# Moving a 128-wide iota, step comparisons and a running sum into a PSUM bank of their own

## The chip, the cores and the metric

The kernel runs on all 8 cores of one Trainium2 chip. Each core computes one batch entry (512 tokens of width 512) and shares nothing with the others. The metric is the device time of the slowest core in microseconds. The profile is that of one execution; its rows are those of its slowest core, core 3.

## The reference, cut to what matters

```python
def ffn(x, Wq, keys, e_down, e_up):          # 4 heads, 4096 experts, top 8 per head
    q1, q2 = split((x @ Wq).reshape(b, t, 4, 2, 64))
    s1, i1 = top_k(q1 @ keys[:, :, 0].T, 8)   # over 128 keys
    s2, i2 = top_k(q2 @ keys[:, :, 1].T, 8)
    score, best = top_k(s1[..., None] + s2[..., None, :], 8)
    expert = (i1 * 128 + i2)[best]
    hidden = silu(x . e_down[expert]) * relu(score)
    return sum(hidden * e_up[expert])
x = x + 0.5 * ffn(layernorm(x))
x = x + attn(layernorm(x))    # x @ W_b_rank @ W_b_state, six butterfly levels, @ W_c_rank @ W_c_model, + D * x
x = x + 0.5 * ffn(layernorm(x))
```

(The `ffn` above is abridged from the reference; all is fp32.)

## The kernel before, in words

**The work.** The 512 tokens are four tiles of 128. `STAGES` = 2 runs the expert layer twice, with the attention branch between. For tiles 1 to 3 (`ND` = 3, 384 columns, `DT`) all 4096 experts are computed densely, 128 at a time (`STEPS` = 32): a *down block* (`down`, L1050) multiplies weights by the transposed tokens into a PSUM bank, ScalarE applies Silu (`silu`, L559), gates multiply it, and an *up block* (`up`, L1065) accumulates over all 32 steps into O[:, 0..2]. fp32 products are made of three fp32r matmuls, of high and low parts: so a down block is 12 matmuls and an up block 9. ScalarE rounds the high parts (`weights_high` L503, `hidden_high` L576), GpSimd or VectorE subtract for the low parts (`weights_low` L381 and L870, `hidden_low` L390 and L855). For tile 0 the 32 chosen experts of each token, and one more shared row, are gathered (`gather` L398, `PICKS` = 33): VectorE takes the inner product with the normalised tokens (`project` L822), ScalarE its Silu and weight (`pick_hidden` L550), VectorE adds the weighted row (`add` L833).

**The gates.** In a down stage VectorE compares the picks with an iota: `eq` against the 32 steps (L806), `gated1` = eq times score (L812), `hot2` against 128 places (L817), in 12 batches of eight rows (`one_hots` L788). ScalarE places `gated1` (`place_values` L539), TensorE multiplies 16 matmuls into two banks of O (`gates` L1036), ScalarE copies the later steps' gates to `hid` (L537) and VectorE multiplies the earlier steps (`gates_mult` L861). Batches come at the down steps 8, 9, 11, 13, 15, 16, 18, 20, 22, 23, 25, 27 (`GATES_AT`). Between these VectorE carries out the ten parts of the top-k merge of the next tiles (`merge` L735). Steps gated later wait in `tmp`, five deep (`NTMP`), and are multiplied by GpSimd (`gate` L438) or, from step 23, by VectorE (`gate` L849). The Silu of step i waits for the gate of step i-5.

**Memory.** PSUM has eight banks: O[:, 0..3] and B[:, 0..3]. Down block i writes B[:, i % 4], and waits for the Silu of step i-4 (L1057). O[:, 3] holds small products of the attention matrices (`state_matrix`, L570 and L1086) in the up stage. From pick 8 (`DOWN_PICKS`), in the up stage, `project` reads the normalised tokens from `xs_p` = B[:, 2] and `add` sums in `acc_p` = B[:, 3]; before that both use SBUF (`xs0`, `acc`). The iotas, `eq` and everything else of the gates are in SBUF.

**The order.** Each engine runs one hand-written list in order, with semaphore waits. The last four down steps (`AHEAD_AT` = 28) carry the first four hidden roundings of the up stage, and picks 4 to 7: each step VectorE runs `gate`, `weights_low`, `add`, `project` (L937 to L941). Then ScalarE does the pick 7, copies `xs0` to `xs_p` (L619) and rounds hidden blocks 4 and 5. GpSimd's list per down step (L478 to L486) is: low weights six steps ahead, gates, gathers, one butterfly level (`butterfly` L411, four multiplies and an add on 64 x 32, stage 0 only) where the step is in `FLY_AT` (11, 15, 19, 23, 27), then a hidden low part. Weights are loaded in pairs by SyncE (L327), two pairs deep; a load waits for the low parts of both blocks of the pair before.

## Time and profile before

| | |
|---|---|
| median of 3 runs | 447.06 us (444.77 to 448.47) |
| the profiled execution | 445.99 us |
| its span on core 3, the slowest | 444.4 us |
| its other cores | 435.9 to 440.0 us |
| busy on core 3: PE, DVE, ACT, POOL | 391.3, 358.1, 229.4, 248.9 us |

The span is from the first to the last instruction; the profiled execution's own time is 1.6 us more. TensorE is PE, VectorE DVE, ScalarE ACT, GpSimd POOL, SyncE SP. "Idle before" a row is how long the engine had nothing to do, with what ended it. On core 3 the head ends at 37.8 us, the down stage of stage 0 at 147.8, its up stage at 227.5; the branch and second top-k end at 266.7, the second down stage at 363.1, the second up stage at the end.

### The profile page before, as it was taken

To read this page: it belongs to the slowest core of one execution; us is meant where nothing else is said; L and a number is where in the kernel's file an instruction comes from. 1 tells how busy PE (TensorE), PEld (TensorE's weight loads), DVE (VectorE), ACT (ScalarE), POOL (GpSimd) and SP (SyncE) were. 2 spreads that over 40 slices of the span, in tenths; PEclk is the share of its full clock that TensorE was granted. 3 is DMA by queue.
4 is the path that set the end of the run, shared out by engine and by line. 5 is a ranking of instruction groups with operands and counts; after the bars stand their busy time and mean duration, and the time that the engine had idled before them with its cause. 6 is when DMAs were issued, how large, how long until landed. Compare 5 with 4: busy or idle time off the path is not lost.

```text
span 444.4 us, 8563 instructions; the slowest of 8 cores (435.9 to 444.4 us)
## 1 busy us (share of the span) xinstructions
PE 391.3 (88%) x2173; PEld 348.9 (79%) x2173; DVE 358.1 (81%) x841; ACT 229.4 (52%) x573; POOL 248.9 (56%) x243
## 2 busy tenths in 40 slices
PE   5798949969799779999889889799999996989887
PEld 5798949969799558777667889799999994757765
DVE  3579967999467988999986689759745598999995
ACT  2333437647545555656642313467776655565561
POOL 2766733599959969889621100002324255989872
PEclk9698979989989989999999999889999999999999
DMA  7306680655445424556560123805553532444542
GB/s 210 114 1 196 188 274 8 189 173 140 159 143 161 123 65 147 186 152 171 173 239 3 47 97 98 268 18 192 201 175 115 177 119 63 133 119 138 168 145 96
DMA packets 30065, 62.02 MB, mean 140 GB/s; under 512 B 9846, under 2 KB 10486, under 8 KB 30016
## 3 DMA queue, kind: packets, MB, share of 16 engines
q1 hardware_dynamic: 20512, 54.05, 37.8%
q0 software_dynamic: 9504, 7.41, 6.3%
q8 instruction: 19, 0.31, 0.3%
q14 instruction: 30, 0.25, 0.2%
HBM read 79.21 MB, written 9.44 MB: 199 GB/s over the span
## 4 chain that ended last, share of the span: by engine, by line
PE 34%; DVE 17%; issue 15%; DMA 13%; POOL 11%; ACT 8%; DVEq 1%; ACTq 0%; POOLq 0%; SPq 0%
PE B L999 20%; PE O L1047 7%; DMA rows<-experts,idx 6%; DMA raw<-weights 5%; DVE w L876 5%; PE O L999 4%; DVE B L846 4%; POOL w L387 3%; DVE rows L830 3%; POOL hs L394 2%; ACT hot L547 2%; ACT w L509 2%; POOL rows L408 2%; POOL fw L422 2%; DMA hid<-query_weights 2%
## 5 line engine op out<-in xcount | busy, mean ns | idle before, releaser
L999 PE MATMUL O<-w,hs 128*128 128x512 f32 x576 | 139.3, 397 | 18.3 <-POOL hs L394 11.6
L999 PEld LDWEIGHTS O<-w,hs 128*128 128x128 f32 x576 | 107.0, 190 | 49.6 <-issue 28.1
L999 PE MATMUL B<-xT,w 128*128 128x384 f32 x768 | 143.4, 343 | 0.0
L999 PEld LDWEIGHTS B<-xT,w 128*128 128x128 f32 x768 | 136.2, 193 | 0.0
L408 POOL DMA_INDIRECT rows<-experts,idx x64 | 80.3, 1254 | 56.9 <-DVE share L776 37.4
L509 ACT CAST w<-raw 128x512 fp32r<-128x512 f32 x128 | 78.5, 618 | 21.8 <-DMA raw<-weights 21.3
L387 POOL TENSOR_TENSOR w<-raw,w 128x512 fp32r<-128x512 f32 x36 | 48.9, 1371 | 47.8 <-ACT w L509 47.5
L1047 PE MATMUL O<-hot 128*128 128x128 f32 x384 | 53.6, 299 | 17.8 <-ACT hot L547 16.8
L1047 PEld LDWEIGHTS O<-hot 128*128 128x128 f32 x384 | 51.2, 212 | 20.9 <-issue 20.9
L394 POOL TENSOR_TENSOR hs<-hid,hs 128x384 fp32r<-128x384 f32 x56 | 59.7, 1069 | 14.0 <-ACT hs L586 12.8
L876 DVE TENSOR_TENSOR w<-raw,w 128x512 fp32r<-128x512 f32 x60 | 64.3, 1072 | 1.1 <-ACT w L509 1.1
L547 ACT COPY hot<-gated 32x256 f32<-32x256 f32 x96 | 38.8, 404 | 12.1 <-DVE gated L812 11.2
L868 DVE TENSOR_TENSOR hid<-hid,O 128x288 f32<-128x288 f32 (+2 forms) x24 | 16.3, 680 | 34.2 <-ACT hid L567 27.4
L554 ACT ACTIVATE hval<-hval 128x1 f32<-128x1 f32 x66 | 13.4, 204 | 57.2 <-DVE rows L830 57.2
L445 POOL TENSOR_TENSOR hid<-hid,tmp 128x128 f32<-128x128 f32 (+1 forms) x28 | 19.4, 713 | 37.2 <-ACT hid L537 33.8
L846 DVE SCALAR_TENSOR_TENSOR B<-rows,hval,B 128x512 f32<-128x512 f32 x48 | 35.7, 743 | 0.0
L830 DVE SCALAR_TENSOR_TENSOR rows<-rows,B 128x512 f32<-128x512 f32 x50 | 33.8, 676 | 2.2 <-DMA rows<-experts,idx 2.2
L999 PE MATMUL B<-xT,wq 128*128 128x256 f32 x192 | 27.0, 304 | 6.4 <-DVE xT L685 6.4
L586 ACT CAST hs<-hid 128x384 fp32r<-128x384 f32 x64 | 32.0, 503 | 0.2 <-issue 0.2
L999 PEld LDWEIGHTS B<-xT,wq 128*128 128x128 f32 x192 | 26.0, 211 | 7.8 <-issue 7.8
L817 DVE TENSOR_TENSOR hot<-iota,pick 128x1024 f32<-128x1024 f32 x24 | 31.6, 1318 | 0.0
L565 ACT ACTIVATE tmp<-B 128x384 f32<-128x384 f32 (+2 forms) x46 | 18.0, 392 | 21.9 <-PE B L999 13.7
(100 smaller groups left out, 406.0 us busy)
## 6 DMA issues: line engine op xcount, KB each, us to landing
raw<-weights SPq DMA_DIRECT2D x64, 512.0 KB, 4.1
lows<-w SPq DMA_DIRECT2D x16, 512.0 KB, 5.9
w<-lows SPq DMA_DIRECT2D x16, 512.0 KB, 5.6
xres<-x SPq DMA_DIRECT2D x4, 256.0 KB, 5.9
hid<-query_weights SPq DMA_DIRECT2D x2, 512.0 KB, 8.7
rows<-last_expert POOLq DMA_DIRECT2D x2, 512.0 KB, 4.4
rows<-experts,idx POOLq DMA_INDIRECT x64, 4.1
y<-xres SPq DMA_DIRECT2D x4, 256.0 KB, 2.0
```

What stands on the lines that cost most here:

```text
L387: pool.tensor_tensor(slot[:, L, :], raw[:, n // 2 % NR, n % 2, :], slot[:, H, :].bitcast(F32), ALU.subtract).then_inc(split_pool, 1)
L394: pool.tensor_tensor(slot[:, L, :], hid[:, u, :], slot[:, H, :].bitcast(F32), ALU.subtract).then_inc(hid_low_pool, 1)
L408: pool.indirect_dma_start(slot, None, experts_d, bass.IndirectOffsetOnAxis(ap=idx[:, k - 1:k], axis=0), bounds_check=last_expert, oob_is_e ...
L509: act.copy(w[:, n % NW, H, :], raw[:, p % NR, n % 2, :]).then_inc(w_high, 1)
L547: ins = act.copy(hot1[rows_of, n % 2, q, :, :], gated1[rows_of, n % 2, :, :])
L586: act.copy(hs[:, u % NH, H, :], hid[:, u, :]).then_inc(hid_high, 1)
L817: dve.tensor_tensor(hot2[:, n % 2, :, :], iota2[:].unsqueeze(1).to_broadcast([P, GB, P]), picks[:, 1, :].unsqueeze(2).to_broadcast([P, GB, ...
L830: dve.scalar_tensor_tensor(out=down_row, in0=down_row, scalar=1.0, in1=xs_row, op0=ALU.mult, op1=ALU.mult, accum_out=hval[:, 0, k:k + 1]). ...
L846: dve.scalar_tensor_tensor(out=sum_out, in0=up_row, scalar=hval[:, 2, k:k + 1], in1=sum_in, op0=ALU.mult, op1=ALU.add).then_inc(added, 1)
L876: dve.tensor_tensor(slot[:, L, :], raw[:, n // 2 % NR, n % 2, :], slot[:, H, :].bitcast(F32), ALU.subtract).then_inc(split_dve, 1)
L999: ins = pe.matmul(out, lhs(a), rhs(b), start=first and k == 0, stop=last and k == 2)
L1047: ins = pe.matmul(out[:, g, :], hot2[:, n % 2, g, :], hot1[:, n % 2, :, g, :], start=True, stop=True)
```

## The change

The iota of 128 is copied to B[:, 3] at the first batch of each stage, and the comparisons `eq` and `hot2` read it there; `eq` lies there too. The iota of 32 is gone from GpSimd. Down blocks rotate over B[:, 0..2], so block i waits for the Silu of i-3. From pick 4 `add` sums in B[:, 3] and `project` reads `xs_p`, which is now O[:, 3]; ScalarE copies it at step 28 ahead of that step's Silu, after a wait for all 12 gate products of the stage. The small attention products go to B[:, 0]. The five butterfly levels run at the down steps 9, 12, 15, 18, 21. ScalarE rounds hidden blocks 4 and 5 ahead of pick 7.

```diff
@@ -46,6 +46,7 @@
...
 NROW = 5
+DOWN_BANKS = 3
 GATES_AT = [8 + n * 7 // 4 for n in range(BATCHES)]
...
@@ -120,7 +121,6 @@
...
         hot2 = sb("hot2", [P, 2, GB, P])
-        eq = sb("eq", [P, GB, STEPS])
         gated1 = sb("gated1", [P, 2, GB, STEPS])
...
@@ -145,7 +145,6 @@
...
         stat = sb("stat", [P, NT, 12])
-        iota1 = sb("iota1", [P, STEPS])
         iota2 = sb("iota2", [P, P])
...
@@ -174,7 +173,10 @@
...
 
-        xs_p, acc_p = B[:, 2, :], B[:, 3, :]
+        xs_p, acc_p = O[:, ND, :], B[:, DOWN_BANKS, :]
+
+        iota_p = B[:, DOWN_BANKS, 0:P]
+        eq = B[:, DOWN_BANKS, P:P + GB * STEPS].rearrange("p (g i) -> p g i", g=GB)
 
...
@@ -204,6 +206,7 @@
...
         eq_done = sem("eq_done")
+        iota_up = sem("iota_up")
         value_done = sem("value_done")
...
@@ -251,7 +254,7 @@
...
         HEAD_LEVELS = 1
-        FLY_AT = [11 + 4 * lvl for lvl in range(LEVELS - HEAD_LEVELS)]
+        FLY_AT = [9 + 3 * lvl for lvl in range(LEVELS - HEAD_LEVELS)]
         MATRIX_AT = [4, 11, 18]
...
@@ -459,8 +462,6 @@
...
             query_weights_low(2)
-            pool.iota(iota1[:], pattern=[[1, STEPS]], base=0, channel_multiplier=0,
-                      allow_small_or_imprecise_dtypes=True).then_inc(const_c, 1)
             pool.iota(iota2[:], pattern=[[1, P]], base=0, channel_multiplier=0,
...
@@ -468,7 +469,7 @@
...
             pool.memset(rows[:], 0.0).then_inc(const_c, 1)
-            pool.wait_ge(const_c, 8)
+            pool.wait_ge(const_c, 7)
             for lvl in range(HEAD_LEVELS):
...
@@ -562,15 +563,15 @@
...
                         act.wait_ge(*gated(s, i - NTMP))
-                    first = act.activation(tmp[:, i % NTMP, 0:a * P], B[:, i % 4, 0:a * P], ACT.Silu)
+                    first = act.activation(tmp[:, i % NTMP, 0:a * P], B[:, i % DOWN_BANKS, 0:a * P], ACT.Silu)
                 if a < ND:
-                    first = act.activation(hid[:, i, a * P:], B[:, i % 4, a * P:DT], ACT.Silu)
+                    first = act.activation(hid[:, i, a * P:], B[:, i % DOWN_BANKS, a * P:DT], ACT.Silu)
                 first.then_inc(silu_done, 1)
...
                 act.wait_ge(m_mm, k + 1)
-                to, of = ((fw[:, 3, :], O[0:RANK, ND, 0:RANK]), (fw[:, 2, :], O[0:RANK, ND, 0:RANK]), (M[:], O[0:RANK, ND, :]))[k]
+                to, of = ((fw[:, 3, :], B[0:RANK, 0, 0:RANK]), (fw[:, 2, :], B[0:RANK, 0, 0:RANK]), (M[:], B[0:RANK, 0, :]))[k]
                 act.copy(to, of).then_inc(m_cp, 1)
...
@@ -608,6 +609,9 @@
...
                             place_values(s, t * NB + b + 1)
+                    if i == AHEAD_AT:
+                        act.wait_ge(g_mult, (s + 1) * BATCHES)
+                        act.copy(xs_p, xs0[:]).then_inc(xs_up, 1)
                     silu(s, i)
...
@@ -615,11 +619,13 @@
...
                         pick_hidden(s, i - AHEAD_AT + EARLY_PICKS - 1)
+                for v in hidden_beside(0):
+                    hidden_high(s, v)
                 pick_hidden(s, DOWN_PICKS - 1)
-                act.copy(xs_p, xs0[:]).then_inc(xs_up, 1)
                 for u in range(STEPS):
-                    for v in hidden_beside(u):
-                        hidden_high(s, v)
+                    if u:
+                        for v in hidden_beside(u):
+                            hidden_high(s, v)
                     if s == 0 and u - 1 - NH + LEAD in MATRIX_AT:
...
@@ -803,18 +809,21 @@
...
                     dve.wait_ge(value_done, n)
-                dve.tensor_tensor(eq[:], iota1[:].unsqueeze(1).to_broadcast([P, GB, STEPS]),
+                if d == 0 and b == 0:
+                    dve.tensor_copy(iota_p, iota2[:]).then_inc(iota_up, 1)
+                    dve.wait_ge(iota_up, s + 1)
+                dve.tensor_tensor(eq, iota_p[:, 0:STEPS].unsqueeze(1).to_broadcast([P, GB, STEPS]),
                                   picks[:, 0, :].unsqueeze(2).to_broadcast([P, GB, STEPS]), ALU.is_equal).then_inc(eq_done, 1)
...
                     dve.wait_ge(placed, n - 1)
-                dve.tensor_tensor(gated1[:, n % 2, :, :], eq[:], picks[:, 2, :].unsqueeze(2).to_broadcast([P, GB, STEPS]),
+                dve.tensor_tensor(gated1[:, n % 2, :, :], eq, picks[:, 2, :].unsqueeze(2).to_broadcast([P, GB, STEPS]),
                                   ALU.mult).then_inc(value_done, 1)
...
                     dve.wait_ge(g_mm, n - 1)
-                dve.tensor_tensor(hot2[:, n % 2, :, :], iota2[:].unsqueeze(1).to_broadcast([P, GB, P]),
+                dve.tensor_tensor(hot2[:, n % 2, :, :], iota_p.unsqueeze(1).to_broadcast([P, GB, P]),
                                   picks[:, 1, :].unsqueeze(2).to_broadcast([P, GB, P]), ALU.is_equal).then_inc(hot2_done, 1)
...
@@ -824,9 +833,9 @@
...
                 down_row = rows[:, n % NROW, 0:D]
-                if k == DOWN_PICKS:
+                if k == EARLY_PICKS:
                     dve.wait_ge(xs_up, s + 1)
-                xs_row = xs0[:] if k < DOWN_PICKS else xs_p
+                xs_row = xs0[:] if k < EARLY_PICKS else xs_p
                 dve.scalar_tensor_tensor(out=down_row, in0=down_row, scalar=1.0, in1=xs_row, op0=ALU.mult, op1=ALU.mult,
...
@@ -839,10 +848,10 @@
...
                     dve.wait_ge(added, n)
-                    if k == DOWN_PICKS:
-                        dve.wait_ge(silu_done, (s + 1) * STEPS)
-                    sum_in = acc[:] if k <= DOWN_PICKS else acc_p
-                    sum_out = acc[:] if k < DOWN_PICKS else acc_p
+                    if k == EARLY_PICKS:
+                        dve.wait_ge(hot2_done, (s + 1) * BATCHES)
+                    sum_in = acc[:] if k <= EARLY_PICKS else acc_p
+                    sum_out = acc[:] if k < EARLY_PICKS else acc_p
                     dve.scalar_tensor_tensor(out=sum_out, in0=up_row, scalar=hval[:, 2, k:k + 1], in1=sum_in,
...
@@ -919,7 +928,7 @@
...
             queries_low(0, 1, 1)
-            dve.wait_ge(const_c, 7)
+            dve.wait_ge(const_c, 6)
             best_and_merge(0, 3)
...
@@ -1053,12 +1062,12 @@
...
                     pe.wait_ge(w_high, n + 1)
-                if i >= 4:
-                    pe.wait_ge(silu_done, s * STEPS + i - 3)
+                if i >= DOWN_BANKS:
+                    pe.wait_ge(silu_done, s * STEPS + i - DOWN_BANKS + 1)
                 else:
...
                 for c in range(KC):
-                    ins = three(B[:, i % 4, 0:DT], lambda a: w[:, n % NW, a, c * P:c * P + P],
+                    ins = three(B[:, i % DOWN_BANKS, 0:DT], lambda a: w[:, n % NW, a, c * P:c * P + P],
                                 lambda b: xT[:, b, c, P:], c == 0, c == KC - 1)
...
@@ -1087,13 +1096,14 @@
...
                     pe.wait_ge(fly, 2 * LEVELS)
-                    pe.transpose(O[0:RANK, ND, 0:RANK], fw[:, 0, :], ident[0:RANK, 0:RANK]).then_inc(m_mm, 1)
+                    pe.wait_ge(silu_done, STEPS)
+                    pe.transpose(B[0:RANK, 0, 0:RANK], fw[:, 0, :], ident[0:RANK, 0:RANK]).then_inc(m_mm, 1)
                 elif k == 1:
                     pe.wait_ge(m_cp, 1)
-                    pe.matmul(O[0:RANK, ND, 0:RANK], fw[:, 1, :], fw[:, 3, :], start=True, stop=True).then_inc(m_mm, 1)
+                    pe.matmul(B[0:RANK, 0, 0:RANK], fw[:, 1, :], fw[:, 3, :], start=True, stop=True).then_inc(m_mm, 1)
                 else:
                     pe.wait_ge(m_cp, 2)
-                    pe.matmul(O[0:RANK, ND, :], fw[:, 2, :], M[:], start=True, stop=True).then_inc(m_mm, 1)
+                    pe.matmul(B[0:RANK, 0, :], fw[:, 2, :], M[:], start=True, stop=True).then_inc(m_mm, 1)
 
...
```

## Rows read from the trace of the kernel before

**Rows 1.** Cores: span, then mean granted clock.
```profile
core 3: 444.4 us, clock 0.962
```

**Rows 2.** Windows, core 3: length, busy us (count) of PE, PEld, DVE, ACT, POOL; clock; DMA.
```profile
37.80:147.80 110.00, 96.33 (x578) 94.31 (x576) 89.18 (x203) 60.88 (x147) 76.94 (x76) 0.93 0.54 166
...
266.70:363.10 96.40, 92.25 (x579) 90.88 (x578) 68.34 (x207) 60.35 (x147) 22.59 (x25) 0.96 0.46 151
```

**Rows 3.** Waits of the span: engine, line, releaser, total us, times, longest.
```profile
PE O L1047 <- ACT hot L547: 16.8, 7, 6.4
...
PE O L999 <- POOL hs L394: 11.6, 15, 3.1
```

**Rows 4.** Timeline of PE: start, us, instruction, [idle before it <- releaser].
```profile
62.14 3.75 PE L1047 MATMUL O<-hot 128*128 128x128 f32 x16 [6.44 <-ACT hot L547]
...
94.88 3.55 PE L1047 MATMUL O<-hot 128*128 128x128 f32 x16 [3.50 <-ACT hot L547]
...
102.45 1.95 PE L1047 MATMUL O<-hot 128*128 128x128 f32 x16
...
121.24 3.08 PE L1047 MATMUL O<-hot 128*128 128x128 f32 x16 [2.86 <-ACT hot L547]
...
150.83 2.32 PE L999 MATMUL O<-w,hs 128*128 128x512 f32 x9 [3.06 <-POOL hs L394]
...
163.12 5.19 PE L999 MATMUL O<-w,hs 128*128 128x512 f32 x15 [2.32 <-POOL hs L394]
```

**Rows 5.** Timeline of PE, second up stage: its third and fourth waits.
```profile
371.81 2.30 PE L999 MATMUL O<-w,hs 128*128 128x512 f32 x9 [1.23 <-POOL hs L394]
376.20 6.39 PE L999 MATMUL O<-w,hs 128*128 128x512 f32 x27 [2.09 <-POOL hs L394]
```

**Rows 6.** One line's instructions: ns min/median/max, first and last start, form.
```profile
L806 DVE TENSOR_TENSOR eq<-iota,pick x24: 413/420/4008, 49.4 to 347.6; 128x256 f32<-128x256 f32 x24
...
L817 DVE TENSOR_TENSOR hot<-iota,pick x24: 1182/1218/2314, 50.9 to 348.5; 128x1024 f32<-128x1024 f32 x24
...
L830 DVE SCALAR_TENSOR_TENSOR rows<-rows,B x50: 672/674/689, 162.0 to 432.6; 128x512 f32<-128x512 f32 x50
...
L830 DVE SCALAR_TENSOR_TENSOR rows<-rows,xs x16: 675/680/1943, 113.1 to 372.1; 128x512 f32<-128x512 f32 x16
...
L846 DVE SCALAR_TENSOR_TENSOR B<-rows,hval,B x48: 741/742/750, 167.5 to 436.0; 128x512 f32<-128x512 f32 x48
L846 DVE SCALAR_TENSOR_TENSOR acc<-rows,hval,acc x14: 737/752/3117, 130.9 to 374.0; 128x512 f32<-128x512 f32 x14
...
L422 POOL TENSOR_SCALAR fw<-fw,fac x24: 352/456/1677, 31.8 to 146.3; 64x32 f32<-64x32 f32 x24
```

**Rows 7.** Timelines of DVE and POOL at 50 and 105 us.
```profile
50.90 1.80 DVE L817 TENSOR_TENSOR hot<-iota,pick 128x1024 f32<-128x1024 f32 x1
...
105.78 4.01 DVE L806 TENSOR_TENSOR eq<-iota,pick 128x256 f32<-128x256 f32 x1
...
50.03 6.77 POOL L387 TENSOR_TENSOR w<-raw,w 128x512 fp32r<-128x512 f32 x4 [3.21 <-ACT w L509]
...
106.98 2.52 POOL L387 TENSOR_TENSOR w<-raw,w 128x512 fp32r<-128x512 f32 x2
```

**Rows 8.** Timelines of POOL and ACT: two butterfly levels, and what waits behind.
```profile
111.52 3.39 POOL L422 TENSOR_SCALAR fw<-fw,fac 64x32 f32<-64x32 f32 x4
...
143.14 4.51 POOL L422 TENSOR_SCALAR fw<-fw,fac 64x32 f32<-64x32 f32 x4
...
118.11 0.39 ACT L565 ACTIVATE tmp<-B 128x256 f32<-128x256 f32 x1 [3.43 <-POOL hid L445]
...
143.68 0.49 ACT L565 ACTIVATE tmp<-B 128x384 f32<-128x384 f32 x1 [2.81 <-PE B L999]
```

**Rows 9.** Lines by form: the down blocks' matmuls; busy us, mean ns | idle before.
```profile
L999 PE MATMUL B<-xT,w 128*128 128x384 f32 x768 | 143.4, 343 | 0.0
```

**Rows 10.** Timeline of DVE, second stage, step 30: a sum that waits.
```profile
366.73 1.94 DVE L846 SCALAR_TENSOR_TENSOR acc<-rows,hval,acc 128x512 f32<-128x512 f32 x1
```

## The prediction

> **What bounds the kernel now.** I read the cores first: the program ends with core 3 [rows 1]; the profiled execution took 445.99 us, 1.6 us over that span and 1.07 us under the median of 447.06. Then the windows by stage: both down stages do the same work on TensorE, but the first takes 110.0 us and the second 96.4, and in the first GpSimd is busy 76.9 us and VectorE 89.2, in the second 22.6 and 68.3 [rows 2]. So TensorE sets the second, and in the first something on GpSimd and VectorE takes some 13 us of it. The waits say what TensorE stands for: the placed gate values of ScalarE (16.8 us) and the hidden low parts of GpSimd (11.6 us) [rows 3]. In time order these are a few holes: 6.44, 3.50 and 2.86 us before gate batches 0, 5 and 9 of stage 0, then 3.06 and 2.32 us before up blocks 0 and 4 [rows 4], and 1.23 and 2.09 us before up blocks 3 and 4 of stage 1, with a like one before block 2 [rows 5]. A hole costs more than itself: the 16 matmuls behind the first three took 3.75, 3.55 and 3.08 us, against 1.95 in a batch without a hole, as the clock had fallen to its lower level of 1.2 GHz while TensorE stood [rows 4].
>
> Why GpSimd is late is seen in the lines by their shortest, median and longest instruction. Every VectorE form with two SBUF inputs is sometimes far longer than its shortest: eq 413 to 4008 ns, hot 1182 to 2314, project 675 to 1943, add 737 to 3117. The same project and add with one input in PSUM never are: 672 to 689 and 741 to 750 in 50 and 48 instructions, with GpSimd as busy beside them [rows 6]. It goes both ways: hot2 at 50.90 takes 1.80 us while GpSimd's four low weights take 6.77, 1.69 each, and eq at 105.78 takes 4.01 us while low weights run [rows 7]; a butterfly multiply takes 352 ns at least [rows 6], four of them 3.39 and 4.51 us for 1.41 [rows 8]. The two engines shut each other out where both read SBUF in such forms.
>
> **The change part by part.**
>
> *Comparisons in PSUM (eq, gated1, hot2: 72 instructions).* Each now has one SBUF input. VectorE's own stretch goes (eq up to 3.6 us at 105.78), and GpSimd's beside it. A length in the new place is not in the trace; the nearest rows, project and add in both places, differ by 6 and 10 ns in median, so the bounds are -0.01 and +0.01 us each, and I take 0. The added copy of the iota (128 columns, twice) is below an eq of 0.41 us [rows 6]; VectorE runs it ahead of batch 0, which waits on ScalarE anyway. At most 0.4 us a stage if that cover went.
>
> On this a page speaks against the change. "Perfetto Trace Analysis" of the Trainium skill, section Optimizing Scalar/DVE Operations, gives VectorE some 60 ns of access overhead on SBUF and 125 on PSUM. By that 72 + 16 instructions would be 65 ns longer, 5.7 us of VectorE in all, perhaps half of it on the path, and the sum 2.9 us smaller. The rows of project, 672 ns with PSUM and 675 without [rows 6], do not show it, and they decide.
>
> *First hole (batch 0).* The path is low weights, load of the next pair, rounding, Silu 7, placement. Two of the four low weights at 50.03 stand ahead of the load: 3.4 us at 1.69, 2.6 undisturbed, a difference of 0.8 by the mean; the second of them carries most of the stretch, since hot2 lies on it [rows 7]. I take 1.2 us. The rest of the 6.44 stays, since the load does. One iota fewer on GpSimd, in the head, is hidden in its wait for the first rounding: 0.
>
> *Second hole (batch 5).* GpSimd must gate steps 9 to 12 before Silu 14 may run. The level of step 11 stood ahead of it; now that of step 12 does, as level 9 falls into GpSimd's free time. The place is the same, the stretch less. VectorE's eq and hot2 there are shorter too, but merges with two SBUF inputs remain and can be shut out as before. Between 0 and 3.5 us; I take 1.3, with a small hole that goes at batch 3.
>
> *Third hole (batch 9).* Silu 21 began at 118.11 after 3.43 us of waiting for GpSimd's gate [rows 8]. On GpSimd the level of step 19, 3.39 us for its multiplies and then its add, stood ahead; it now stands one step sooner, and without VectorE's comparisons beside it is nearer 1.41. That frees 2.0 us, and the level of step 15 ahead of it, stretched alike, up to as much. The hole of 2.86 goes, with 3.08 - 1.95 = 1.1 of the slow clock: 4.0. I keep 0.5 back: 3.5.
>
> *Start of up stage 0.* Level 5 ran from 143.14, 4.51 us of multiplies [rows 8], and stood ahead of gather 7 and the low part of hidden block 0. Level 4 (step 23) moves ahead as well. Both now lie at 18 and 21, where GpSimd has free time behind step 22. So the 3.06 before block 0 goes. Before block 4 stood the chain project 6, pick 7, the copy to xs_p, rounding of blocks 4 and 5, low part 4. The copy is gone from there, the roundings come ahead of pick 7, and project and add lose what they waited: 1.26 for each stretched project (1.94 - 0.68). So the 2.32 goes too. With the small holes between them that is some 6.0 (the waits for GpSimd's low parts are 11.6 in all [rows 3], and 4.3 of it goes to the next part); VectorE still has `gate` and `weights_low` with two SBUF inputs in each of these steps, so I take 5.0. Above: 6.0; below: 2.
>
> *Start of up stage 1.* Three sums like that of 366.73 take 1.94 [rows 10] for 0.74: 3.6 us of VectorE's list, which paces gathers, and these stand ahead of the low parts. With the earlier roundings this removes most of 1.23 + 2.09 + about 1.0 for the one before block 2, 4.3. I take 3.5 (1.5 to 4.3).
>
> *Does the rest of an up stage keep it?* There VectorE and GpSimd run with hardly a pause and TensorE follows them; they start sooner by what is removed, so the end does too. What they have not won, they take back: I deduct 1.5.
>
> *Added waits.* Block i waits for Silu i-3. No down block waited for anything in its 768 matmuls: idle 0.0 [rows 9]. The tightest is block 31, which ends where the hole of 3.06 begins, at 147.8 [rows 4], and so starts at 145.5 with 12 x 187 = 2.24 us of work; Silu 28 ended at 144.17 [rows 8]: 1.3 us to spare. Cost 0; if that is used up, up to one block (2.2 us). ScalarE's copy at step 28 waits for the last gate product; behind it stand Silu 28, a weight rounding and hidden block 0. Silu 28 already waited 2.81 us [rows 8], for the gate of step 23, which VectorE runs after that same product; the copy, some 0.6 us (estimated from 0.49 for a Silu of 384 columns), fits in. Cost 0 (0 to 0.6 a stage).
>
> *Sum.* 1.2 + 1.3 + 3.5 + 5.0 + 3.5 - 1.5 = 13.0. 445.99 - 13.0 = 433.0 for the profiled execution, and with the 1.07 to the median 434.0.
>
> **The rivals.**
>
> *GpSimd falls behind by the levels (chance 0.12).* Steps 9 to 21 now hold five levels where steps 11 to 19 held three. If merges stretch them as before, 4 to 5 us each, two more lie ahead of the gates that Silu 21 waits for, and the second and third holes stay or grow by a level. For it: the long levels of rows 8. Against it: GpSimd is idle before step 11 in stage 0. Then the terms 1.3 and 3.5 go: 438.8.
>
> *Three banks tie TensorE to ScalarE (chance 0.05), the slower side.* ScalarE takes gate copies and placements ahead of each Silu, and raw weights it waits for. If Silu i-3 ends after block i-1, each of the 24 batches shows a hole; at 1.0 us each that is 24 us against the 13 saved, so 458; it decides from 0.54 us a batch. Against it: idle 0.0 and 1.3 us to spare at the tightest [rows 4, 8, 9]. The same page, section Matmul Optimizations, advises to use all eight banks, which is this rival's rule.
>
> *The shutting out does not follow the inputs (chance 0.08).* If it goes by the output or by any SBUF operand, hot2 and gated1 (SBUF outputs) stay stretched and only picks 4 to 7, the moved levels and roundings help: some 6 us, 441. Against it: project's output is in SBUF and its PSUM form is never stretched [rows 6].
>
> **How the numbers follow.** Forecast 0.75, rivals 0.12, 0.05, 0.08. Low end: all holes named but the first go whole (3.5 + 2.9 + 6.0 + 4.3, slow clock 2.7, first 1.2: 20.6), 426.5; I go to 427. High end: first and second rival, the lower bounds of both up stages (2 + 1.5 + 1.2 + 3.5 - 1.5 = 6.7): 440.4, and to the third rival: 442. A change below 1% is about what a measurement of this kernel cannot tell from none, 442.6 to 451.5. Faster: 0.75 + 0.11 + 0.05 = 0.91, down to 0.90 for the edges. Same: 0.06. Slower: 0.04.
>
> **What would show it.** Right: eq, gated and hot2 with a longest within 0.1 us of the shortest; a first down stage near 103 us with no hole before batch 9; up block 0 of stage 0 begins as the last down block ends; no add of picks 5 to 7 above 0.8 us; no idle before down blocks. Wrong: L806 still with instructions of several us; ScalarE waiting for GpSimd's gate before Silu 14 or 21 as long as before; TensorE waiting in the down blocks for Silu; holes that come back later in the up stages as waits for low parts, so that both up stages last as before.

## The result, and the profile after

The changed kernel took 429.51 us (median; 427.64 to 437.04, 6 runs), the kernel before 447.11 (441.73 to 448.47, 6 runs) on the same chip: ratio 0.9633, 95% interval 0.9581 to 0.9685. In a second comparison the two were 429.04 and 442.40 us, ratio 0.9687 (0.9647 to 0.9727). The forecast was 434.0, from 427 to 442, and a saving of 13.0 us; by the medians the two comparisons saved 17.6 and 13.4, by the ratios 16.4 and 13.8. In some executions the cores of a die are granted a clock of 0.92 or less and the time is longer: the medians hold all executions, the ratios leave the slow ones out, so where the two differ the ratio is the one to go by.

The cores of the profiled execution (span, granted clock; 427.64 us in all), and the windows of the slowest one. Columns of the windows as in [rows 2]:

```profile
core 0: 425.9 us, clock 0.984
core 1: 426.1 us, clock 0.980
...
core 4: 422.1 us, clock 0.980
```

```profile
35.00:138.10 103.10, 92.85 (x579) 91.40 (x578) 77.60 (x207) 61.00 (x147) 67.09 (x79) 0.95 0.59 181
252.80:348.70 95.90, 91.11 (x579) 89.47 (x578) 66.32 (x208) 60.86 (x148) 21.35 (x25) 0.98 0.48 152
```

The first down stage is 103.1 us for 110.0 [rows 2], the second 95.9 for 96.4. VectorE is 11.6 us and GpSimd 9.9 us less busy in the first, with the same work but for one small copy (the counts differ a little by where the windows are cut). That compares core 1 with core 3; on core 1 itself VectorE's busy time in this stage fell from 96.5 to 77.6 us, GpSimd's from 76.9 to 67.1. Nearly all of it was waiting inside instructions.

Core 3 was the exception before: 444.4 us, against a median of 437.6 over the eight cores. To keep such differences out, the parts below are compared by the median of the eight cores, each length being from the first matmul of a stage's down blocks to the last, and from there to the end of its up blocks (after the last down stage: to the end of the span). They are worked out from the matmuls of each core's trace, one profiled execution for each kernel; a second one of the changed kernel gave 102.5 for the 103.3 below and the other parts within 0.5 us.

| us, median of 8 cores | head | down 0 | up 0 | between | down 1 | up 1 | span |
|---|---|---|---|---|---|---|---|
| before | 35.4 | 107.0 | 81.5 | 37.1 | 95.7 | 81.2 | 437.6 |
| changed | 35.4 | 103.3 | 76.2 | 37.7 | 95.9 | 77.4 | 424.3 |

So 3.7 us come from the first down stage, 5.3 and 3.8 from the two up stages: the parts named in the forecast, and nothing from the others. (Medians of parts do not add up exactly to that of the whole.)

The holes of TensorE in the changed kernel (timeline, core 1, columns as in [rows 4]):

```profile
56.94 3.75 PE L1056 MATMUL O<-hot 128*128 128x128 f32 x16 [5.10 <-ACT hot L548]
...
87.35 3.15 PE L1056 MATMUL O<-hot 128*128 128x128 f32 x16 [1.91 <-ACT hot L548]
...
111.70 2.02 PE L1056 MATMUL O<-hot 128*128 128x128 f32 x16 [0.79 <-ACT hot L548]
...
125.68 2.02 PE L1056 MATMUL O<-hot 128*128 128x128 f32 x16 [1.83 <-DVE hid L877]
...
137.97 2.25 PE L1008 MATMUL O<-w,hs 128*128 128x512 f32 x9
...
140.60 2.33 PE L1008 MATMUL O<-w,hs 128*128 128x512 f32 x9 [0.39 <-POOL hs L397]
...
144.16 4.69 PE L1008 MATMUL O<-w,hs 128*128 128x512 f32 x18 [1.23 <-POOL hs L397]
```

Read against [rows 4]: the first hole stands (5.10), the second is 1.91 for 3.50, the third 0.79 for 2.86 and its batch runs at the upper clock level (2.02 us for 3.08), the 3.06 before up block 0 is gone, and the 2.32 before block 4 with it. New are 1.83 before batch 11, where core 3 had 0.36, and 1.23 before up block 2, which seven of the eight cores show. In the second up stage the holes of 1.23 and 2.09 [rows 5] are gone; the one of 1.0 before block 2 stands. Waits and forms (columns as in [rows 3], [rows 9] and [rows 6]):

```profile
PE O L1056 <- ACT hot L548: 12.2, 7, 5.1
...
PE O L1008 <- POOL hs L397: 3.3, 7, 1.2
```

```profile
L1008 PE MATMUL B<-xT,w 128*128 128x384 f32 x768 | 140.3, 338 | 0.0
```

```profile
L815 DVE TENSOR_TENSOR B<-B,pick x24: 420/425/433, 48.0 to 333.2; 128x256 f32<-128x256 f32 x24
...
L821 DVE TENSOR_TENSOR gated<-B,pick x24: 408/420/426, 49.0 to 333.8; 128x256 f32<-128x256 f32 x24
...
L826 DVE TENSOR_TENSOR hot<-B,pick x24: 1184/1212/1218, 49.9 to 334.1; 128x1024 f32<-128x1024 f32 x24
...
L839 DVE SCALAR_TENSOR_TENSOR rows<-rows,O x58: 671/673/686, 137.4 to 414.2; 128x512 f32<-128x512 f32 x58
...
L855 DVE SCALAR_TENSOR_TENSOR B<-rows,hval,B x56: 740/743/756, 142.6 to 417.6; 128x512 f32<-128x512 f32 x56
L855 DVE SCALAR_TENSOR_TENSOR acc<-rows,hval,acc x6: 740/950/1710, 119.8 to 346.4; 128x512 f32<-128x512 f32 x6
L855 DVE SCALAR_TENSOR_TENSOR B<-rows,hval,acc x2: 1976/1978/1980, 139.0 to 348.7; 128x512 f32<-128x512 f32 x2
...
L769 DVE TENSOR_TENSOR s<-s,i x16: 406/418/2822, 39.8 to 297.2; 128x256 bf16<-128x256 bf16 x16
...
L425 POOL TENSOR_SCALAR fw<-fw,fac x24: 352/357/1051, 29.5 to 113.5; 64x32 f32<-64x32 f32 x24
```

None of the forms that now read PSUM is stretched any more (eq 4008 to 433, hot2 2314 to 1218 at the most [rows 6]), and they cost nothing for being in PSUM: 425 against 420 in the median, 1212 against 1218. What kept two SBUF inputs still waits, like the merge's product (2822) and the early sums (1710). So does the sum of pick 4, which writes the new bank but still reads `acc` and the row from SBUF: 1.98 us in both stages (1.96 to 1.99 in all 16 on the eight cores), where the same form took 0.75 at pick 8 before. That is 1.2 us of VectorE in each stage, which the change left where it was. GpSimd's butterfly multiplies have a median of 357 for 456 [rows 6]. No down block waits for a bank.

### The profile page after: what moved, and what is told of

Its sections match the earlier page's. It is cut to its first block, busy times and chain, and to the rows that moved or that the text cites. A ratio compares the mean times of both kernels' runs of the same rounds, so it can differ in the third digit from the quotient of the medians.

```text
span 426.1 us, 8569 instructions; the slowest of 8 cores (422.1 to 426.1 us)
## 1 busy us (share of the span) xinstructions
PE 383.0 (90%) x2173; PEld 341.9 (80%) x2173; DVE 336.6 (79%) x843; ACT 229.3 (54%) x573; POOL 233.7 (55%) x242
## 4 chain that ended last, share of the span: by engine, by line
PE 33%; DVE 20%; issue 17%; ACT 10%; DMA 9%; POOL 8%; DVEq 1%; ACTq 0%; POOLq 0%; SPq 0%
PE B L1008 17%; PE O L1056 7%; DMA rows<-experts,idx 5%; DVE w L885 4%; DMA raw<-weights 4%; ACT w L510 4%; POOL hs L397 4%; PE O L1008 4%; DVE rows L839 3%; DVE B L855 3%; ACT hot L548 3%; POOL rows L411 2%; POOL w L390 1%; PE O L1143 1%; DVE i L722 1%
## 5 line engine op out<-in xcount | busy, mean ns | idle before, releaser
L1008 PE MATMUL O<-w,hs 128*128 128x512 f32 x576 | 137.4, 394 | 11.7 <-DVE hs L868 7.0
L1008 PE MATMUL B<-xT,w 128*128 128x384 f32 x768 | 140.3, 338 | 0.0
L1008 PEld LDWEIGHTS B<-xT,w 128*128 128x128 f32 x768 | 133.0, 189 | 0.0
L411 POOL DMA_INDIRECT rows<-experts,idx x64 | 78.0, 1219 | 60.4 <-DVE share L782 37.5
L510 ACT CAST w<-raw 128x512 fp32r<-128x512 f32 x128 | 78.4, 617 | 19.8 <-DMA raw<-weights 19.1
L1056 PE MATMUL O<-hot 128*128 128x128 f32 x384 | 52.0, 293 | 15.0 <-ACT hot L548 12.2
L885 DVE TENSOR_TENSOR w<-raw,w 128x512 fp32r<-128x512 f32 x60 | 60.3, 1005 | 1.4 <-ACT w L510 1.4
L855 DVE SCALAR_TENSOR_TENSOR B<-rows,hval,B 128x512 f32<-128x512 f32 x56 | 41.6, 744 | 1.7 <-ACT hval L558 1.7
L555 ACT ACTIVATE hval<-hval 128x1 f32<-128x1 f32 x66 | 13.4, 203 | 51.4 <-DVE rows L839 51.4
L839 DVE SCALAR_TENSOR_TENSOR rows<-rows,O 128x512 f32<-128x512 f32 x58 | 39.1, 674 | 1.0 <-DMA rows<-experts,idx 1.0
L448 POOL TENSOR_TENSOR hid<-hid,tmp 128x128 f32<-128x128 f32 (+1 forms) x28 | 17.5, 641 | 38.0 <-ACT hid L538 33.3
L826 DVE TENSOR_TENSOR hot<-B,pick 128x1024 f32<-128x1024 f32 x24 | 29.0, 1208 | 0.0
```

What stands on the lines that cost most here:

```text
L411: pool.indirect_dma_start(slot, None, experts_d, bass.IndirectOffsetOnAxis(ap=idx[:, k - 1:k], axis=0), bounds_check=last_expert, oob_is_e ...
L510: act.copy(w[:, n % NW, H, :], raw[:, p % NR, n % 2, :]).then_inc(w_high, 1)
L826: dve.tensor_tensor(hot2[:, n % 2, :, :], iota_p.unsqueeze(1).to_broadcast([P, GB, P]), picks[:, 1, :].unsqueeze(2).to_broadcast([P, GB, P ...
L839: dve.scalar_tensor_tensor(out=down_row, in0=down_row, scalar=1.0, in1=xs_row, op0=ALU.mult, op1=ALU.mult, accum_out=hval[:, 0, k:k + 1]). ...
L855: dve.scalar_tensor_tensor(out=sum_out, in0=up_row, scalar=hval[:, 2, k:k + 1], in1=sum_in, op0=ALU.mult, op1=ALU.add).then_inc(added, 1)
L885: dve.tensor_tensor(slot[:, L, :], raw[:, n // 2 % NR, n % 2, :], slot[:, H, :].bitcast(F32), ALU.subtract).then_inc(split_dve, 1)
```

## The experiments

All ratios are to the kernel before, run in turn on the same chip. The bounds of a ratio are half a per cent to one per cent wide each way, 2 to 4 us; finer statements rest on the stage lengths and holes, medians of eight cores.

### Levels alone

```diff
-        FLY_AT = [11 + 4 * lvl for lvl in range(LEVELS - HEAD_LEVELS)]
+        FLY_AT = [9 + 3 * lvl for lvl in range(LEVELS - HEAD_LEVELS)]
```

> The kernel before with the butterfly levels at steps 9, 12, 15, 18, 21 and nothing else. Main theory (the changed kernel is faster because forms with two SBUF inputs no longer shut GpSimd out, and because late levels are out of the way of the first hidden low parts): the hole of 3 us before up block 0 of stage 0 goes, holes before batches 5 and 9 stay within 1 us of 3.5 and 2.8, since the levels are as stretched as before; 443 to 445 us. Rival (GpSimd falls behind by the levels): the hole before batch 5 or 9 grows by 2 us or more, 447 or above.

There is no ratio. Of four executions only the profiled one, 444.64 us, had no core at a clock near 0.91; the other three (449.92 to 450.88, hence a median of 450.2) are left aside. Three executions of the kernel before with no such core took 442.51 to 443.23. So 444.64 lies in the range of the main theory, 443 to 445, but beside its like it is 1.4 to 2.1 us more and no gain. The stage lengths say the same: the first down stage is 110.5 us for 107.0, its up stage 79.9 for 81.5, the median core 439.4 for 437.6. The hole before batch 9 grew from 2.8 to 4.9, where one within 1 us of 2.8 was expected, and a gated product took 7.5 us (one line's instructions, shortest/median/longest; then VectorE and GpSimd beside it, core 0):

```profile
L812 DVE TENSOR_TENSOR gated<-eq,pick x24: 410/419/7512, 50.0 to 347.1; 128x256 f32<-128x256 f32 x24
...
108.47 7.51 DVE L812 TENSOR_TENSOR gated<-eq,pick 128x256 f32<-128x256 f32 x1 [0.17 <-DVE eq L806]
...
108.52 2.51 POOL L387 TENSOR_TENSOR w<-raw,w 128x512 fp32r<-128x512 f32 x2
111.00 2.80 POOL L445 TENSOR_TENSOR hid<-hid,tmp 128x256 f32<-128x256 f32 x4
113.77 1.25 POOL L387 TENSOR_TENSOR w<-raw,w 128x512 fp32r<-128x512 f32 x1
114.99 0.71 POOL L445 TENSOR_TENSOR hid<-hid,tmp 128x256 f32<-128x256 f32 x1
```

The hole before up block 0 went, as the main theory had it, and up 0 is 1.5 us shorter. So the rival's mechanism is real: more GpSimd work in front of the gates, with VectorE comparisons to be shut out by it.

### Comparisons alone

The kernel before with these parts of the change (three banks for the down blocks, the iota and `eq` in the fourth, `xs_p` in O[:, 3] and the small attention products in B[:, 0]; the picks read PSUM only from pick 8, and levels and roundings stand where they stood):

```diff
+        iota_p = B[:, DOWN_BANKS, 0:P]
+        eq = B[:, DOWN_BANKS, P:P + GB * STEPS].rearrange("p (g i) -> p g i", g=GB)
...
-                dve.tensor_tensor(eq[:], iota1[:].unsqueeze(1)...
+                dve.tensor_tensor(eq, iota_p[:, 0:STEPS].unsqueeze(1)...
```

> The kernel before with the iota and the step comparisons in PSUM, three banks for down blocks, and the copy of the tokens in O; picks, levels and first roundings as before. Main theory: comparisons, gated and hot2 all within 0.1 us of their shortest, butterfly multiplies mostly near 0.36 us, hole before batch 9 shorter by 2 us, first down stage shorter by 3 to 5 us: 441 to 444 us. Rival (the shutting out does not follow the inputs): 446 to 448 us and stretched comparisons.

442.78 us for 446.55, ratio 0.9903 (0.9853 to 0.9954), as expected. The down stage is 102.6 us for 107.0, the hole before batch 9 is 0.79 with the levels still at 11 to 27; the one before up block 0 is 1.9 for 3.0 and that before block 4 is 2.3 as before. Each of the three forms keeps within 0.04 us of its shortest, on all eight cores.

### Three banks alone

```diff
-                if i >= 4:
-                    pe.wait_ge(silu_done, s * STEPS + i - 3)
+                if i >= 3:
+                    pe.wait_ge(silu_done, s * STEPS + i - 2)
...
-                    ins = three(B[:, i % 4, 0:DT], ...
+                    ins = three(B[:, i % 3, 0:DT], ...
```

> The kernel before with down blocks over three banks and nothing else; the fourth bank stands empty till the picks' sum. Main theory: no down block waits, 446 to 448 us as before. Rival (three banks tie TensorE to ScalarE): waits of TensorE for Silu in the down blocks and 450 us or more.

446.47 us for 446.55, ratio 0.9994 (0.9944 to 1.0044). The down blocks' group, in the lines by form:

```profile
L999 PE MATMUL B<-xT,w 128*128 128x384 f32 x768 | 145.9, 348 | 0.3 <-DMA w<-lows 0.3
```

The only 0.3 us of waiting in 768 matmuls is for a load of low parts, none is for ScalarE. The bank costs nothing, and the rival of three banks falls.

### The changed kernel, with picks 4 to 7 back in SBUF

```diff
-                xs_row = xs0[:] if k < EARLY_PICKS else xs_p
+                xs_row = xs0[:] if k < DOWN_PICKS else xs_p
...
-                    sum_in = acc[:] if k <= EARLY_PICKS else acc_p
-                    sum_out = acc[:] if k < EARLY_PICKS else acc_p
+                    sum_in = acc[:] if k <= DOWN_PICKS else acc_p
+                    sum_out = acc[:] if k < DOWN_PICKS else acc_p
```

The copy of the tokens stands after pick 7 again, as in the kernel before.

> The changed kernel with picks 4 to 7 back in SBUF (sum and tokens), the copy of the tokens after pick 7 again; all else as changed. Main theory: sums and products of picks 4 to 7 stretch to 1.9 us again, 1 to 3 us come back at the start of each up stage: 433 to 435 us. Rival (only comparisons and levels counted): 429 to 431 us.

437.90 us, ratio 0.9795 (0.9692 to 0.9898), worse than either theory had it. Up 0 is 80.3 us and up 1 81.4, for 76.2 and 77.4 in the changed kernel: 4.1 and 4.0 us. The sums in SBUF are seven a stage for three:

```profile
L853 DVE SCALAR_TENSOR_TENSOR acc<-rows,hval,acc x14: 737/1513/3872, 121.3 to 366.6; 128x512 f32<-128x512 f32 x14
```

TensorE meets the loss as further holes before up blocks 3, 6 and 8 of up 0 (core 6; the first of these rows, before block 2, is there in the changed kernel as well):

```profile
145.24 2.28 PE L1006 MATMUL O<-w,hs 128*128 128x512 f32 x9 [1.23 <-POOL hs L397]
148.80 2.30 PE L1006 MATMUL O<-w,hs 128*128 128x512 f32 x9 [1.28 <-POOL hs L397]
...
156.81 2.30 PE L1006 MATMUL O<-w,hs 128*128 128x512 f32 x9 [1.20 <-POOL hs L397]
...
162.84 2.52 PE L1006 MATMUL O<-w,hs 128*128 128x512 f32 x10 [1.25 <-DVE hs L866]
```

By the median of the cores, up block 3 begins 1.3 us later than in the changed kernel, block 6 2.7 and block 9 4.1, and from there to the end the lag stays at 4.1: what is lost at the start of an up stage is not won back.

### The changed kernel, with the levels back at 11 to 27

The diff of the first experiment, reversed, on the changed kernel.

> The changed kernel with the butterfly levels back at steps 11, 15, 19, 23, 27. Main theory: with the comparisons in PSUM the first down stage stays near 103 us, and the late levels bring back a hole of 2 to 3 us before up block 0 of stage 0: 432 to 434 us. Rival (the levels at 9 to 21 are no gain, since alone they lengthened the first down stage by 3.5 us): 427 to 429.5 us.

433.38 us, ratio 0.9783 (0.9738 to 0.9828), as expected; the hole is back (core 1):

```profile
142.97 7.44 PE L1008 MATMUL O<-w,hs 128*128 128x512 f32 x28 [1.90 <-POOL hs L397]
```

The down stage is 103.5 us, up 0 76.9 for 76.2. By the stage lengths the levels are worth some 1 us here, by the ratios 1.0 to 1.5% (0.9783 for 0.9687 and 0.9633), 4 to 7 us. The median core took 426.9 to 429.6 us in four of its executions and 423.5 to 425.5 in six of the changed kernel, which is between the two. The size between these stays open, the sign does not. Together with the first experiment: 107.0 became 110.5 where VectorE's comparisons were in SBUF and 103.5 became 103.3 where they were in PSUM. So in these pairs the earlier levels pay only with the comparisons moved.

### The changed kernel, with pick 7 ahead of the roundings again

```diff
-                for v in hidden_beside(0):
-                    hidden_high(s, v)
                 pick_hidden(s, DOWN_PICKS - 1)
                 for u in range(STEPS):
-                    if u:
-                        for v in hidden_beside(u):
-                            hidden_high(s, v)
+                    for v in hidden_beside(u):
+                        hidden_high(s, v)
```

> The changed kernel with hidden blocks 4 and 5 rounded after pick 7 again. Main theory: a hole of 1 to 2 us before up block 4 in each stage, 431 to 433 us. Rival (pick 7 is no longer late once its product is in PSUM): no hole there and 429 to 430 us.

431.32 us, ratio 0.9720 (0.9675 to 0.9766), which by itself does not tell it from the changed kernel. The holes before up block 4 that the theory named are not there (nothing in stage 0, 0.15 us in stage 1), so that expectation missed; but up 0 is 77.0 for 76.2 and up 1 78.4 for 77.4, and TensorE waits 1.1 us for 0.4 in up blocks 6 to 8 of stage 0 (median of the cores). About 1 us a stage, by the lengths.

### The changed kernel, with the comparisons back in SBUF

```diff
-        iota_p = B[:, DOWN_BANKS, 0:P]
+        iota_p = iota2[:]
```

with `eq` in SBUF, too, and without the copy of the iota.

> The changed kernel with both iota reads and eq in SBUF, the fourth bank empty until pick 4; picks, levels and roundings as changed. Main theory: comparisons of up to 4 us again and a first down stage some 7 us longer (with the levels at 9 to 21 it was 110.5 us without them), second stage as changed: 436 to 439 us. Rival (the picks and levels were the gain and the comparisons only rode along): 429 to 432 us.

438.37 us, ratio 0.9896 (0.9841 to 0.9951). The first down stage is 109.9 us, the second 95.8; the comparison again takes up to 4516 ns, and the hole before batch 9 is 4.9 us. Beside the changed kernel on the same chip (0.9687, 0.9647 to 0.9727) the comparisons are worth 9.3 us of 13.4 here. This and the 8.1 us of the run with the picks back add up to more than the whole change, so the parts are not to be added: with the levels early the comparisons give 6.6 us of the first down stage (109.9 to 103.3), with the levels late 4.4 (107.0 to 102.6).

### Inputs or outputs

Only `eq` back in SBUF; the iota stays in PSUM. So the comparison reads one operand from SBUF and writes SBUF, the product reads two from SBUF.

```diff
-        eq = B[:, DOWN_BANKS, P:P + GB * STEPS].rearrange("p (g i) -> p g i", g=GB)
+        eq = eq_sb[:]
```

> The changed kernel with eq in SBUF and the iota still in PSUM: the comparison reads one operand from SBUF and writes SBUF, the product gated reads two from SBUF. Main theory (two SBUF inputs shut out, outputs do not): all 24 comparisons stay within 0.1 us of 0.42, some gated take 1 us or more in stage 0; 430 to 433 us. Rival (the output's place counts): comparisons are stretched as well.

433.08 us, just above the 430 to 433 expected, ratio 0.9774 (0.9737 to 0.9812), and one line of each:

```profile
L816 DVE TENSOR_TENSOR eq<-B,pick x24: 409/416/425, 48.4 to 336.7; 128x256 f32<-128x256 f32 x24
...
L822 DVE TENSOR_TENSOR gated<-eq,pick x24: 411/424/2323, 49.5 to 337.3; 128x256 f32<-128x256 f32 x24
```

The writer into SBUF is not stretched, the reader of two is. The sum of pick 4 in the changed kernel is the counterpart: it writes PSUM, reads two from SBUF and takes 1.98 us. That the output's place decides is ruled out for these forms from both sides.

### A version with the first placement earlier

The first hole, and a like one of 2.88 us in stage 1, stand before the first gate batch, whose values ScalarE places only after Silu 7 and a weight rounding. Here it places them a step earlier.

```diff
-                    if i + 1 == GATES_AT[0]:
+                    if i + 2 == GATES_AT[0]:
                         place_values(s, 0)
```

> The changed kernel with ScalarE placing the values of gate batch 0 one step earlier, ahead of Silu 7 instead of after it. Main theory: the hole of 2.88 us before the first batch of stage 1 shrinks to about 1 us and takes some of the slow clock with it, in stage 0 the hole shrinks by about 1.5 us: 424 to 427 us. Rival (in stage 0 the placement is ready only when the raw load is): only stage 1 gains, 427 to 428.5 us.

425.93 us, ratio 0.9600 (0.9554 to 0.9647). To set it beside the changed kernel, both ran again on one chip:

> The changed kernel itself, on the chip of the next three: about 0.963 of the kernel before by its first measurement; the theories do not differ on it.

> The kernel with the earlier placement once more, beside the changed kernel on one chip: 3 to 4 us less than it by the stage lengths (second down stage 92.3 us for 95.9); the rival, that the shorter stage is given back, has the two within 1 us.

429.04 us and 426.55, ratios 0.9687 and 0.9611 (0.9558 to 0.9663), 3.4 us apart by the ratios. In stage 1, core 7 of the second run:

```profile
270.73 2.02 PE L1056 MATMUL O<-hot 128*128 128x128 f32 x16 [0.81 <-ACT hot L548]
```

The hole is 0.81 for 2.88 and the 16 matmuls take 2.02 us where, in the changed kernel, they took 3.60. The second down stage is 92.2 us for 95.9. In stage 0 the hole shrinks by some 0.7 us only, for the 1.5 expected: the rounding ahead of the placement still waits 2.21 us for its load of weights (core 1 of the second run), which is the rival's reason.

### Three moves in the order

On top of the earlier placement, the second level stands at step 10 instead of 12, and the sum of each early pick one batch later.

```diff
-        FLY_AT = [9 + 3 * lvl for lvl in range(LEVELS - HEAD_LEVELS)]
+        FLY_AT = [9, 10, 15, 18, 21]
...
                     one_hots(s, *divmod(n, NB))
+                    if n - 1 > EARLY:
+                        add(s, n - EARLY - 2)
                     if n:
                         gates_mult(s, *divmod(n - 1, NB))
-                    if n > EARLY:
-                        add(s, n - EARLY - 1)
                     if n >= EARLY:
                         project(s, n - EARLY)
+                add(s, BATCHES - EARLY - 2)
```

> The earlier placement, and two more moves in stage order: butterfly level 2 at down step 10 in place of 12, so that it runs in GpSimd's free time and not ahead of the gates of steps 9 to 12; and the sum of each early pick one batch later on VectorE, so that its wait for ScalarE stands behind the comparisons of the next batch. Main theory: the hole before batch 5 falls from 2.1 to below 1 us, that before batch 11 from 1.8 to below 0.5 us, 3 to 5 us less than the earlier placement alone. Rival: later sums hold up the gathers of picks 6 and 7 and the time comes back as holes at the start of the up stages.

417.49 us (416.01 to 418.60, 6 runs) for 442.40, ratio 0.9427 (0.9387 to 0.9466): 8.1 us below the earlier placement alone by the ratios, where 3 to 5 were expected, and 11.6 below the changed kernel on the same chip. Timeline of TensorE (core 3):

```profile
86.47 3.65 PE L1057 MATMUL O<-hot 128*128 128x128 f32 x16 [2.04 <-ACT hot L548]
...
110.85 2.02 PE L1057 MATMUL O<-hot 128*128 128x128 f32 x16 [0.79 <-ACT hot L548]
```

The hole before batch 11 is gone on all cores, and so is the one of 1 us before up block 2 of stage 1. The hole before batch 5 is 1.2 us by the median of the cores, not below 1, and 2.0 on this slowest core, so that part of the expectation missed. The rival, holes at the start of the up stages, did not come. Down 0 is 95.8 us for 100.4 with the placement alone, down 1 91.2 for 92.2, up 0 and up 1 75.0 and 76.2 for 76.1 and 77.4. How much each of the last two moves gave was not tried apart.

## Why the prediction was right, and where not

**The mechanism** is as the forecast had it. Forms with one input moved to PSUM are never stretched, GpSimd gains beside them, and it does not matter where the output lies.

**The price of an operand in PSUM** was put at 0, and is: 425 against 420 ns, 1212 against 1218. "Perfetto Trace Analysis" of the Trainium skill, section Optimizing Scalar/DVE Operations, gives VectorE some 60 ns of access overhead on SBUF and 125 on PSUM. The rows of these forms do not show that difference, and they decide.

**First hole, 1.2 us.** This term failed. By the median of the cores the hole is 4.2 us before, and 4.8 and 4.3 in the two profiles of the changed kernel. I had read it from the slowest core, where hot2 lay on the low weights ahead of the load that counted. In the profile after, the rounding that the placement stands behind waits for its load, which was issued before the two low weights of this time (ScalarE, SyncE and GpSimd, core 1):

```profile
53.63 0.62 ACT L510 CAST w<-raw 128x512 fp32r<-128x512 f32 x1 [2.21 <-DMA raw<-weights]
...
48.92 0.33 SPq L330 DMA_DIRECT2D raw<-weights  x1
...
50.33 2.52 POOL L390 TENSOR_TENSOR w<-raw,w 128x512 fp32r<-128x512 f32 x2 [1.49 <-ACT w L510]
```

The stretch is gone (2.52 for two), but the load does not hang on it.

**Second hole, 1.3 us.** Right: 3.5 to 2.1 us by the median, and 0.4 before batch 3 gone.

**Third hole, 3.5 us.** In direction right, and 2.0 us of hole and the slow clock of its batch went. The comparisons alone did that, with the levels at their old steps (0.79 before batch 9), so the share given to the level that moved ahead was not needed. What it opened was not foreseen: batch 11 now waits 1.8 us for 0.7. VectorE's list before it (core 1):

```profile
119.84 1.15 DVE L855 SCALAR_TENSOR_TENSOR acc<-rows,hval,acc 128x512 f32<-128x512 f32 x1 [2.57 <-ACT hval L558]
120.92 1.77 DVE L839 SCALAR_TENSOR_TENSOR rows<-rows,xs 128x512 f32<-128x512 f32 x1
```

A sum in SBUF that waits 2.57 us for ScalarE, then a product stretched by 1.1 us, both ahead of the comparisons of batch 11. These two stood there before too; that they are what is late next is borne out by the last version, in which the sum comes later and the hole is gone, though the second level moved with it. I should have gone on to ask that after the third hole. Together the down stage gave 3.7 us by the median (4.5 in the second profile), where the three terms had 6.0; on core 3 against core 1 it was 6.9.

**Up stages, 5.0 and 3.5 us.** Right in size: 5.3 and 3.8. The reasons were sized unevenly. The picks in PSUM are worth 4.1 and 4.0 us, the roundings about 1 us each, the late levels about 1 us of stage 0 once the comparisons are in PSUM; I had put 3 us on the levels. They overlap. Of the three sums of 1.94 us that the forecast relieved in stage 1 (3.6 us), the first is pick 4's, which still takes 1.98; two were relieved, 2.4 us. The 1.5 us kept back for what an up stage takes back was too much: at up block 6 of stage 0 TensorE is 5.7 us earlier than before, at the end of the stage 5.3.

**The sum.** 6.0 for the down stage, 8.5 for the up stages, less 1.5, made 13.0; measured are 3.7 and 9.1, 12.8. That these meet is in part luck: 2.3 us too much in the down stage stand against 2.1 too little in the up stages (9.1 for 8.5 less 1.5).

**Added waits.** Right at 0: no Silu is waited for, and three banks alone change nothing (0.9994). ScalarE's copy at step 28 takes 0.59 us, and Silu 28 follows it at once.

**The rival of the levels** (0.12) is real only without the moved comparisons, where the early levels lengthen the down stage by 3.5 us. With these it does not appear. I had treated the two edits as adding; they do not.

**The slowest core.** The profiled core 3 before was 6.8 us above its median core, the slowest after 1.8 above. That is a difference between two executions, and not the change: in the second comparison the slowest core is 2.8 us above the median one in both kernels (median of 11 executions of the kernel before, 1.4 to 6.2, and of 6 of the changed one, 2.4 to 4.6). The changed kernel took the same time in both comparisons, 429.5 and 429.0 us; the kernel before took 447.1 and 442.4. So 13.4 us is the better figure for the saving; what made the kernel before slower in the first comparison is not on record.

## What to carry to other kernels

Look for VectorE forms whose longest is several times their shortest while GpSimd is busy: the cure is not fewer instructions but one operand elsewhere, and here a PSUM bank was free for it, as the down blocks waited for nothing. Try edits that load one engine and edits that relieve it together, as one alone can be a loss (the levels alone: 3.5 us more in the down stage, 1.5 less in the up stage; a gain with the rest). Where a running sum changes its place, look at the one instruction that reads the old place: here it took 1.98 us for 0.75. After each hole that is removed, read what the next wait is: three moves in the order then gave 11.6 us, nearly as much as the change.

## What the runs showed of the hardware

A form with a single SBUF tensor input can be stretched as well: the clamp of 32 columns (`tensor_scalar`), in the changed kernel,

```profile
L785 DVE TENSOR_SCALAR clamp<-i x6: 161/546/1056, 44.0 to 303.5; 128x32 f32<-128x32 f32 x6
```

takes 161 to 1056 ns. It reads one tensor from SBUF and two constants; the longest ran from 44.03 to 45.09 us beside two low weights of GpSimd that ended at 45.04. So two SBUF inputs are enough to be shut out in the forms seen here, but they are not the only case. And in the kernel with the early levels alone a 256-column product waited 7.5 us, through eight GpSimd instructions that followed each other from 108.52 to 115.70 us; it ended at 115.98. The product did not get in between those, and the runs do not show what would have let it in.
